# Windowed attention with routed experts: score products in 32-column tiles, and seven value products through the output weights

## The edit

- Score products: `prod` has a buffer for each of the 7 positions. The positions are taken in the order 0, 2, 4, 6, 1, 3, 5. Each score product has 32 weight columns in place of 112 and its own 32 columns of the array; two positions share one 32-row strip of the bank, the second adding to the first. They are issued in two groups, four and three, each with one wait and one signal.
- GpSimd multiplies the queries of the fourth, sixth and seventh position in that order, as before three of seven. Its sums of values are gone.
- Each of the seven weighted value products goes through the output weights by itself, accumulated in PSUM.
- Keys and values are kept for three sequences in place of four, the fourth over the first, to make room for `prod`.

```diff
-        KV = B * (L + 2 * PAD)
-        attn_mem = sb("attn_mem", [P, 2 * KV + 3 * CH])
+        KEEP = 3
+        KV = KEEP * (L + 2 * PAD)
+        attn_mem = sb("attn_mem", [P, 2 * KV + (3 + WIN) * CH])
+        prod = attn_mem[:, 2 * KV + 3 * CH:].rearrange("p (r n) -> p r n", r=WIN)
...
-        POOL_W = (1, 2, 5)
+        ORDER = (0, 2, 4, 6, 1, 3, 5)
+        FIRSTS = 4
+        POOL_J = (3, 5, 6)
...
-        ADDS = [(1, 0, 2), (3, 2, 4), (3, 1, 4), (1, 0, 6)]
-        QUAD, LAST = 2, 3
-        UNITS = [(3, QUAD), (1, LAST), (2, None)]
+        PVS = 4
...
-            return c // CPS, (c % CPS) * CH
+            return c // CPS % KEEP, (c % CPS) * CH
...
-            def add(c, n):
-
-                at, src, products_needed = ADDS[n]
-                pool.wait_ge(pv_ready, WIN * c + products_needed)
-                if n == QUAD:
-
-                    pool.wait_ge(sums_ready, len(ADDS) * c + n)
-                nc.gpsimd.tensor_tensor(pv[:, at, :], pv[:, at, :], pv[:, src, :], ALU.add).then_inc(sums_ready, 1)
...
-                on(qk, i + 2, 1)
-                on(qk, i + 2, 2)
+                on(qk, i + 2, 3)
                 on(ln2, i - 1)
-                on(add, i, 0)
                 on(weigh, i + 1)
                 on(qk, i + 2, 5)
-                on(add, i, 1)
-                on(add, i, QUAD)
-                on(add, i, 3)
+                on(qk, i + 2, 6)
...
+                if c >= CPS * KEEP:
+                    act.wait_ge(pv_ready, WIN * (c - CPS * KEEP + 2))
...
-                if w >= 4:
-                    dve.wait_ge(sums_ready, len(ADDS) * c + {4: 0, 5: QUAD, 6: 1}[w] + 1)
-                elif c and w == 0:
-                    dve.wait_ge(sums_ready, len(ADDS) * c)
-                elif c:
-                    dve.wait_ge(wo_done, len(UNITS) * (c - 1) + {1: 2, 2: 3, 3: 1}[w])
-                nc.vector.tensor_tensor(pv[:, w % 4, :], ps_exp[n % 2][:], valsT[:, b, o + w:o + w + CH],
+                if n >= PVS:
+                    dve.wait_ge(wo_done, n - PVS + 1)
+                nc.vector.tensor_tensor(pv[:, n % PVS, :], ps_exp[n % 2][:], valsT[:, b, o + w:o + w + CH],
                                         ALU.mult).then_inc(pv_ready, 1)
...
-                at = (WIN - 1 - w) * H
-                nc.tensor.matmul(ps_score[0:WH, :], heads[:, at:at + WH], prod[:, n % 3, :], start=(w == 0), stop=(w == WIN - 1)).then_inc(scored, 1)
+                for j in js:
+                    at, odd = divmod(ORDER[j] * H, 2 * H)
+                    last = nc.tensor.matmul(ps_score[at * 2 * H:(at + 1) * 2 * H, :], heads[:, odd:odd + 2 * H], prod[:, j, :],
+                                            start=(odd == 0), stop=(odd != 0 or j == FIRSTS - 1), tile_position=(0, at * 2 * H),
+                                            skip_group_check=True)
+                last.then_inc(scored, 1)
...
-            def out_unit(c, u):
-                at, add = UNITS[u]
...
+            def out_part(c, w):
+                n = WIN * c + w
+                pe.wait_ge(pv_ready, n + 1)
+                if w == 0 and c:
                     pe.wait_ge(x2_ready, c)
                 for t in range(NT):
-                    last = nc.tensor.matmul(ps_att[:, t * D:(t + 1) * D], pv[:, at, t * P:(t + 1) * P], wo_sb[:],
-                                            start=(u == 0 and t == 0), stop=(u == len(UNITS) - 1 and t == NT - 1),
+                    last = nc.tensor.matmul(ps_att[:, t * D:(t + 1) * D], pv[:, n % PVS, t * P:(t + 1) * P], wo_sb[:],
+                                            start=(w == 0 and t == 0), stop=(w == WIN - 1 and t == NT - 1),
                                             skip_group_check=True)
                 last.then_inc(wo_done, 1)
...
                 for w in range(WIN):
-                    on(score, i + 2, w)
+                    if w == 3:
+                        on(score, i + 2, range(FIRSTS))
+                    if w == 6:
+                        on(score, i + 2, range(FIRSTS, WIN))
...
+                    if w:
+                        on(out_part, i, w - 1)
                     if w == 5:
-                        on(out_unit, i, 0)
                         on(turn_fw, i + 1)
                     if w + 2 < WIN:
                         on(spread_w, i, w + 2)
-                on(out_unit, i, 2)
-                on(out_unit, i, 1)
+                on(out_part, i, WIN - 1)
...
-    wide_heads = np.zeros((P, (2 * WIN - 1) * H), np.float32)
-    wide_heads[:, (WIN - 1) * H:WIN * H] = heads
+    wide_heads = np.concatenate([heads, np.zeros_like(heads), heads], axis=1)
```

More of the change, by code:

```diff
@@ L67, in build @@
         x_tok = sb("x_tok", [P, TILES, D])
-        KV = B * (L + 2 * PAD)
-        attn_mem = sb("attn_mem", [P, 2 * KV + 3 * CH])
-        keysT, valsT = (attn_mem[:, j * KV:(j + 1) * KV].rearrange("p (b l) -> p b l", b=B) for j in range(2))
-        queriesT = attn_mem[:, 2 * KV:].rearrange("p (r n) -> p r n", r=3)
+        KEEP = 3
+        KV = KEEP * (L + 2 * PAD)
+        attn_mem = sb("attn_mem", [P, 2 * KV + (3 + WIN) * CH])
+        keysT, valsT = (attn_mem[:, j * KV:(j + 1) * KV].rearrange("p (b l) -> p b l", b=KEEP) for j in range(2))
+        queriesT = attn_mem[:, 2 * KV:2 * KV + 3 * CH].rearrange("p (r n) -> p r n", r=3)
+        prod = attn_mem[:, 2 * KV + 3 * CH:].rearrange("p (r n) -> p r n", r=WIN)
         w_hi = sb("w_hi", [P, K, E, F], F32R)
@@ L100, in build @@
         conn_p, count_w = share(w_raw_mem, [(WH, NCI), (P, 2, P)])
-        products = sb("products", [P, 3 * CH])
-        prod, = share(products, [(P, 3, CH)])
+        HOTS = K * TILES * (P + 2 * SLOTS) // 2
         upto, ahead, passed, empty, from_tile, from_part, second, token, unused = share(
-            products, [(P, E, TILES), (P, E, TILES), (1, SLOTS, E)] + [(P, SLOTS)] * 6)
+            attn_mem[:, HOTS:], [(P, E, TILES), (P, E, TILES), (1, SLOTS, E)] + [(P, SLOTS)] * 6)
         values = sb("values", [P, 4 * CH])
@@ L120, in build @@
         ident = sb("ident", [P, P])
-        heads = sb("heads", [P, (2 * WIN - 1) * H])
+        heads = sb("heads", [P, 3 * H])
         hidT = sb("hidT", [P, 2, F])
@@ L233, in build @@
         pv_ready = sem("pv_ready")
-        sums_ready = sem("sums_ready")
         wo_done = sem("wo_done")
@@ L403, in ln2, with qk @@
                 scale_and_bias(moments2[:, c % 2], ln2_scaled)
-            def qk(c, w):
-                if w == POOL_W[0]:
+            def qk(c, j):
+                w = ORDER[j]
+                if j == POOL_J[0]:
                     pool.wait_ge(qkv_ready, 3 * (c + 2 if c % CPS < CPS - 1 else c + 1))
                 b, o = cols(c)
[L409 to L412, removed]
+                if c and j < FIRSTS:
+                    pool.wait_ge(scored, 2 * c - 1)
+                elif c:
+                    pool.wait_ge(scored, 2 * c)
+                nc.gpsimd.tensor_tensor(prod[:, j, :], queriesT[:, c % 3, :],
                                         keysT[:, b, o + w:o + w + CH], ALU.mult).then_inc(qk_by_pool, 1)
@@ L528, in qkv_out @@
                 if c >= 3:
-                    act.wait_ge(scored, WIN * (c - 2))
+                    act.wait_ge(scored, 2 * (c - 2))
+                if c >= CPS * KEEP:
+                    act.wait_ge(pv_ready, WIN * (c - CPS * KEEP + 2))
                 dst = [queriesT[:, c % 3, :], keysT[:, b, PAD + o:PAD + o + CH], valsT[:, b, PAD + o:PAD + o + CH]]
@@ L535, in scoresT_out @@
             def scoresT_out(c):
-                act.wait_ge(scored, WIN * (c + 1))
+                act.wait_ge(scored, 2 * (c + 1))
                 if c:
@@ L698, in ln1, with qk @@
                 measure(x_tok[:, c * NT:(c + 1) * NT, :], stats1, moments1[:, c % 2], ln1_stats, c)
-            def qk(c, w):
-                if w in POOL_W:
+            def qk(c, j):
+                if j in POOL_J:
                     return
                 b, o = cols(c)
-                if w == 0:
+                w = ORDER[j]
+                if j == 0:
                     dve.wait_ge(pads_zero, 1)
                     dve.wait_ge(qkv_ready, 3 * (c + 2 if c % CPS < CPS - 1 else c + 1))
[L708 to L711, removed]
+                if c and j < FIRSTS:
+                    dve.wait_ge(scored, 2 * c - 1)
+                elif c:
+                    dve.wait_ge(scored, 2 * c)
+                nc.vector.tensor_tensor(prod[:, j, :], queriesT[:, c % 3, :],
                                         keysT[:, b, o + w:o + w + CH], ALU.mult).then_inc(qk_ready, 1)
@@ L781, in pvs @@
                 dve.wait_ge(spread_done, n + 1)
-                if w >= 4:
-                    dve.wait_ge(sums_ready, len(ADDS) * c + {4: 0, 5: QUAD, 6: 1}[w] + 1)
-                elif c and w == 0:
-                    dve.wait_ge(sums_ready, len(ADDS) * c)
-                elif c:
-                    dve.wait_ge(wo_done, len(UNITS) * (c - 1) + {1: 2, 2: 3, 3: 1}[w])
```

(20 more changed lines are left out.)

## The computation

```python
Kw, Vw = Kp[:, :, idx], Vp[:, :, idx]            # idx: l + (0..6), padded by 3
scores = jnp.einsum('bhld,bhlwd->bhlw', Q, Kw) / np.float32(np.sqrt(DH))
attn = jax.nn.softmax(scores, axis=-1)
...
fw = attn * conn                                  # conn: one row of 7 weights a head
fw = fw / (fw.sum(axis=-1, keepdims=True) + 1e-09)
out = jnp.einsum('bhlw,bhlwd->bhld', fw, Vw)
out = out.transpose(0, 2, 1, 3).reshape(b, l, d)
return out @ wo.T + bo
...
x = x + _L0_attn_ref(_layernorm(x, axis=-1), ...)
x = x + _L0_ffn_ref(_layernorm(x, axis=-1), ...)
```

## Where the time went without the edit

| | |
|---|---|
| time, median of 3 runs | 473.74 us (471.08 to 474.25) |
| profiled execution, its own time | 470.56 us |
| its span | 468.6 us |
| TensorE busy (matmul) | 375.6 us, 80% |
| VectorE busy | 289.7 us, 62% |
| ScalarE busy | 200.2 us, 43% |
| GpSimd busy | 300.7 us, 64% |

### One profiled run, no edit

The page is one execution under the profiler, slowest core; times in us unless marked ns, Lnnn a source line. Parts: engine busy times, 40 slices in busy tenths (PEclk is TensorE's granted clock), DMA queues, the critical chain, the costliest instruction groups (busy, mean ns, idle before and its releaser), DMA issues.

```text
span 468.6 us, 7622 instructions
## 1 busy us (share of the span) xinstructions
PE 375.6 (80%) x2074; PEld 286.9 (61%) x2074; DVE 289.7 (62%) x843; ACT 200.2 (43%) x408; POOL 300.7 (64%) x328
## 2 busy tenths in 40 slices
PE   1869997989788677832479999999999999999900
PEld 1324554655546355621368888888888888788700
DVE  2655877698998988649844455444554455444245
ACT  4743531623213212227525555555555555455500
POOL 3543988998789956507646666666666666666400
PEclk9998999999998987755679999999999999999965
DMA  8462100002102020010011111111111111111079
GB/s 219 109 194 81 46 23 23 2 0 69 35 33 69 0 68 25 23 45 1 1 34 41 47 47 47 51 47 47 47 49 50 46 47 48 46 47 47 28 230 318
DMA packets 26950, 28.49 MB, mean 61 GB/s; under 512 B 3553, under 2 KB 21345, under 8 KB 26913
## 3 DMA queue, kind: packets, MB, share of 16 engines
q1 hardware_dynamic: 21520, 17.75, 13.2%
q0 software_dynamic: 4544, 9.39, 7.4%
q10 hardware_dynamic: 848, 0.89, 0.7%
HBM read 19.06 MB, written 8.95 MB: 60 GB/s over the span
## 4 chain that ended last, share of the span: by engine, by line
PE 55%; DVE 19%; POOL 11%; DMA 6%; issue 5%; ACT 2%; SPq 1%; ACTq 0%; DVEq 0%; POOLq 0%
PE ps_att L1111 12%; PE ps_fw L1102 6%; PE ps_proj L959 4%; PE ps_proj L1093 3%; PE ps_exp L1095 3%; PE ps_exp L1093 3%; PE ps_proj L1095 3%; PE ps_proj L1094 3%; PE ps_exp L1094 3%; DVE values L789 2%; DVE attn_mem L868 2%; POOL values L428 2%; DMA xn_mem<-token_rows,slot_meta 2%; DVE products L711 2%; POOL products L412 2%
## 5 line engine op out<-in xcount | busy, mean ns | idle before, releaser
L472 POOL DMA_INDIRECT parts<-values,slot_meta x71 | 70.0, 985 | 51.2 <-ACT values L620 50.3
L465 POOL DMA_INDIRECT xn_mem<-token_rows,slot_meta x71 | 69.2, 975 | 26.5 <-issue 21.0
L919 DVE TENSOR_TENSOR soft_b<-soft_a,ps_exp 128x512 f32<-128x512 f32 x71 | 48.8, 688 | 53.2 <-ACT soft_a L607 48.1
L1111 PE MATMUL ps_att<-w_sb,hidT 128*128 x568 | 75.2, 275 | 0.6 <-ACT values L620 0.5
L1111 PEld LDWEIGHTS ps_att<-w_sb,hidT 128*128 128x128 f32 x568 | 69.0, 192 | 0.9 <-issue 0.9
L607 ACT ACTIVATE soft_a<-ps_proj 128x512 f32<-128x512 f32 x71 | 42.5, 598 | 44.8 <-PE ps_proj L1095 44.8
L971 PE MATMUL ps_score<-products,heads 128*112 128x512 f32 x112 | 57.2, 605 | 2.1 <-DVE products L711 1.3
L613 ACT COPY hidT<-ps_fw 128x512 f32<-128x512 f32 x71 | 41.5, 585 | 37.8 <-PE ps_fw L1102 37.7
L428 POOL TENSOR_TENSOR values<-values 128x512 f32<-128x512 f32 x32 | 44.8, 1402 | 11.7 <-DVE values L789 10.6
L899 DVE CAST hi_mem<-ps_tr 128x128 fp32r<-128x128 f32 x71 | 20.7, 292 | 51.0 <-PE ps_tr L1078 51.0
L789 DVE TENSOR_TENSOR values<-ps_exp,attn_mem 128x512 f32<-128x512 f32 x56 | 37.8, 683 | 17.1 <-PE ps_exp L1012 12.9
(11 more groups left out here) (144 smaller groups left out, 730.2 us busy)
## 6 DMA issues: line engine op xcount, KB each, us to landing
w_raw_mem<-in_w SPq DMA_DIRECT2D x16, 256.0 KB, 3.7
attn_mem<-parts SPq DMA_DIRECT2D x8, 512.0 KB, 7.4
token_rows<-x2n SPq DMA_DIRECT2D x8, 260.0 KB, 3.7
x_tok<-in_x SPq DMA_DIRECT2D x8, 256.0 KB, 6.3
out_y<-x_tok SPq DMA_DIRECT2D x8, 256.0 KB, 5.3
xn_mem<-token_rows,slot_meta POOLq DMA_INDIRECT x71, 2.6
parts<-values,slot_meta POOLq DMA_INDIRECT x71, 2.3
w_raw_mem<-in_conn ACTq DMA_DIRECT2D x1, 504.9 KB, 8.0
```

What stands on the lines that cost most here:

```text
L465: nc.gpsimd.indirect_dma_start(out=xg[r], out_offset=None, in_=token_rows[:, :], in_offset=bass.IndirectOffsetOnAxis(ap=slot_meta[:, s, 0: ...
L472: nc.gpsimd.indirect_dma_start(out=parts[:, :], out_offset=bass.IndirectOffsetOnAxis(ap=slot_meta[:, s, 2:3].bitcast(U32), axis=0), in_=y[ ...
L919: nc.vector.tensor_tensor(hid[:, r % 2, :], sil[:, r % 2, :], ps_up[r % 2][:], ALU.mult).then_inc(hid_ready, 1)
L1111: last = nc.tensor.matmul(ps_y[:, 0:D], hidT[:, r % 2, j * P:(j + 1) * P], w2_sb[:, bass.ds(e, 1), j, :].rearrange("p a d -> p (a d)"), st ...
```

## Measured

The kernel now needs 2.7% less time.

The changed kernel takes 460.79 us (median, 458.67 to 461.51), against 473.38 us for the kernel before, measured beside it: a ratio of 0.9734, 95% interval 0.9686 to 0.9783, so 2.2 to 3.1% faster. The profiled execution has a span of 456.8 us, 11.8 us less than before.

What follows compares the result with a forecast made beforehand. The prediction took GpSimd to set the 18.4 us attention step, with TensorE and VectorE close behind and limiting afterwards. A step of about 17 us, eight times 1.4 us saved, gave 11 us and a forecast of 462 us, between 450 and 474.

Steps and rivals of the forecast that it cites:

- first reason: In the attention part, GpSimd sets the 18.4 us from one chunk's residual to the next, with TensorE and VectorE close behind.
- GpSimd sets the step: Attention part, residual to residual every 18.4 us: GpSimd, busy 15.54 of 16 us in one window, 13.37 in the next, limits.
- GpSimd loses 5.6 us of work a chunk, and TensorE its waits for it: GpSimd's four sums a chunk go, 5.6 us; TensorE's idle time before output products that they ended goes, 0.8 us a chunk.
- The tiles run side by side, 2.5 to 3 us a chunk: Score products on TensorE: four 32-column tiles overlap, 2.5 to 3 us a chunk in place of 7.2, saving 4.3 us.
- 56 output products cost 4.6 us more: TensorE issues 56 output products a chunk for 24, at 0.14 us each, adding 4.6 us.
- TensorE becomes the limit, with VectorE; the step falls to 17 us: Attention step falls from 18.4 to about 17 us: TensorE's 15 us, the wait at its start and some coupling with VectorE.
- The way to a slower kernel, tiles that run one after another: Score tiles don't overlap: TensorE gains 4.6 us a chunk, step about 20 us, time near 488 us; slower by over 1%: 0.15.
- Eight steps at 1.4 us, 11 us in all: Attention part: eight chunk steps each 1.4 us shorter give 11 us; dispatch and experts stay as they are.

## Afterwards

### Why the prediction was right in its time, and wrong in its first reason

The main cause of the measured 2.7%: GpSimd's four sums a chunk held VectorE up, and the change took them away, while the 32-column tiles made room on TensorE for the output products that replace them. Between the first and the last chunk's residual (the addition that ends a chunk's attention), VectorE does the same work in 100.6 us in place of 110.0, and the stretch falls from 129.0 to 114.3 us. When sums that no engine waits for were put back on GpSimd, VectorE's busy time rose to 108.3 us and the kernel took 0.9977 of the time before, in place of 0.9734.

Where the loss shows is not where the sums stand. Some 7.5 of the 9.5 us lay in two operations of 128x4 elements on the routing weights. Ten of their twelve runs were slow before; two of the ten ended with a sum, and eight with GpSimd's addition of a bias or its splitting of weights. With the sums gone, those two operations of GpSimd lie further ahead, and one run of twelve is slow. When memsets, which read nothing, stood in the sums' places, they pushed the two back again and eleven of the twelve were slow (10.7 us, for 2.8 in the changed kernel); but VectorE's busy time rose by 2.0 us only, so its other operations took some 5.8 us less, and eight of them that lay beside memsets alone were not held up at all. With the reading sums it rose by 7.7 us.

- **"GpSimd sets the step."** This step failed. GpSimd was busy 105.9 of 129.0 us, but its own time is not the main part of what cost. Occupied again by the memsets for as long as by the added sums (29.0 and 30.8 us), GpSimd slowed the stretch by 3.2 us; the sums slowed it by 10.4. What the sums did was to VectorE: 9.5 us of the 14.7 us gained are VectorE's busy time, for which the prediction had no term. The trace before showed it in one place: an operation on 128x4 elements that took 1.0 us in the mean (6.1 us in six).
- **GpSimd loses 5.6 us of work a chunk, and TensorE its waits for it.** The sizes were right: GpSimd's busy time fell by 39.8 us in seven steps, 5.7 us each. The waits for the results were not the point, since the kernel with sums that nobody waits for took 0.9977 of the time before, and the one with the tiles and the real sums 1.0009.
- **The tiles run side by side, 2.5 to 3 us a chunk.** Right: 12.3 us for 76 passes is 0.16 us a pass and 2.3 us a chunk, 4.9 us less than before (4.3 forecast). The Trainium skill, "TensorE: Matmul & The Clock Gate", Part 3, has 2.38 times for three such tiles; the trace shows more: 0.45 us a wide pass against 0.16 us is 2.8 times over groups of four and three.
- **56 output products cost 4.6 us more.** Right: 7.6 us for 3.4, so 4.2.
- **TensorE becomes the limit, with VectorE; the step falls to 17 us.** Nearly right: 16.3 us, with TensorE busy 104.7 and VectorE 100.6 of 114.3 us. The way to a slower kernel, tiles that run one after another, was overpriced: with score products of 112 columns again and all else of the change kept, TensorE was busy 119.7 of 125.0 us and the kernel took 1.0053 of the time before (474.15 us), where the prediction had a step of 20 us and 488. The step came to 17.9 us, less than the 18.4 before: TensorE took part of the work into its idle time (22.2 us before, 5.4 here), and the last steps have no scores. That kernel was slower only because its first residual came 7.7 us later.
- **Eight steps at 1.4 us, 11 us in all.** The sum came out by two errors against each other: seven steps gained 2.1 us each, 14.7 us, and the first residual came 2.3 us later. The net 12.4 us are near the 12.6 us of the medians.

Neither half of the change is worth much alone: the tiles with GpSimd's sums kept took 1.0009 of the time before, the output products on TensorE with 112-column scores 1.0053. With both undone, what is left (seven buffers, the new order and groups, three sequences of keys and values) cost 0.9%, by a first residual that comes 6.3 us later.

VectorE standing still beside GpSimd is what the Trainium skill, "SBUF — State Buffer", "Who interferes with whom", states: whichever of the two issues second waits until the first is done, and two SBUF inputs on VectorE collide with a GpSimd instruction that reads SBUF, not with one that only writes. The trace agrees: the 128x4 product of two arrays took 0.97 us beside GpSimd's splitting of weights and 0.17 us alone, and a 128x512 product took 0.68 us beside a memset. The other small operation, the sum with a constant, has one SBUF input, so it isn't this case; it took up to 1.24 us beside reading operations of GpSimd, and beside a memset alone 0.39 us, for 0.16 us alone.

Three things stay open. Of the 10.4 us that the added sums cost, 2.7 us are not VectorE's busy time; later work of GpSimd may be it, and no run separates that. GpSimd's real sums were busy 39.2 us where the added ones were busy 30.8 (66 to 196 us), so what the last 8 us of its occupation cost is not shown. And why the pipeline fills later with the new buffers and groups was not tried.

### What to carry to other kernels

A busy engine can cost through a neighbour that it holds up: compare the duration of the same small operation beside and away from the suspect before calling it the limit by its busy share, and look which of the suspect's operations stands there: it may be another one that was pushed back. To tell the two apart, put the work back with nobody waiting for it, once in a form that collides and once in one that doesn't. When work is moved from one engine to another, price the receiving engine at the same time: here the move paid only because the tiles had freed TensorE by the same amount.

### What the runs showed of the hardware

- VectorE's sum of 128x4 elements with a constant takes 0.16 us alone and up to 1.24 us beside a reading operation of GpSimd; it ends as that one ends (104.46 and 104.42 us). So a small operation can pay most of a whole GpSimd operation. Beside a memset alone it took 0.39 us and ended as the memset did (186.17 and 186.14 us).
- A GpSimd memset of 1.04 us beside VectorE's 128x512 product of two SBUF operands left that at 0.68 us; beside a product on GpSimd the same product took 1.58 us (from 100.60 us in the changed kernel).
- TensorE's clock has two levels, 2.4 and 1.2 GHz (granted 1.00 and 0.50), and a stretch shows their mix (with tiles and GpSimd's sums it was 0.50 from 76 to 80 us and 1.00 from 84 to 88 us). With tiles and GpSimd's sums, TensorE was busy 97.7 of 125.6 us and had 0.81; with 112-column scores and all output products it was busy 119.7 of 125.0 us and had 1.00. A tile pass took 16.5 / 76 = 0.22 us in the first of these, 0.16 us in the changed kernel (0.97): part of the work taken from TensorE came back in passes at the lower clock.
